# Reordered steps in the second attention, and a reordered opening of the expert layer that gets its first gate factors from TensorE

## The edit

It has four parts.

1. In `OwnSteps` the step `AV` of the done head stands behind the third score piece instead of ahead of it, on every engine.
2. GpSimd makes the low query weights of the second pair of heads ahead of the halves of head 1 (it still waits for the same maximum first).
3. The experts' opening: the gate factors of steps 0 to 5 (`DIRECT`) don't come through DRAM. TensorE multiplies the transposed gates by a matrix of zeros and ones (`hot`, 66x128 a step), which puts an expert's factor into its 64 partitions, into the banks of `TP`, `LG` and `GT`, two steps at a time (`ones`). VectorE multiplies by it straight from there (`e_ug` is then Silu times factor, `e_mid` the up half times that). The gates by transfer begin with step 6, and one more load of weights (17 steps' worth in place of 12) is issued ahead of them. GpSimd's part is gone; VectorE makes all low weights, the first three ahead of the loop. ScalarE casts the first weights after the second norm, VectorE copies the transposed input out (`xF`), TensorE does the router's transposes ahead of `gate_up(1)`.
4. ScalarE takes a square root of a constant behind its last cast, so that the table for the last norm is loaded there.

```diff
-            steps += one("Q", new + 1) + one("AV", done) + piece(S, new, 2) + piece(T, old, 1) + piece(PV, old, 0)
+            steps += one("Q", new + 1) + piece(S, new, 2) + one("AV", done) + piece(T, old, 1) + piece(PV, old, 0)
...
                             pool.wait_ge(s_neg, u)
+                            if u == 1:
+                                own.low_weights(pool, "q", 1)
                             pool.wait_ge(s_sel, u)
...
-                        own.low_weights(pool, n, p)
+                        if (n, p) != ("q", 1):
+                            own.low_weights(pool, n, p)
...
-    GATES = [2, 4, 5, 11, 11]
-    EARLY, AFTER = 5, [0, 0, 1, 1, 3]
+    DIRECT = 6
+    GATES = [4, 5, 9, 9]
+    EARLY, AFTER = 6, [0, 0, 1, 3]
...
+        direct = [TP[:, 0, :], TP[:, 1, :], LG[:, 0, :], LG[:, 1, :], GT[:, 0:OP], GT[:, OP:TQ]]
...
-            @block.gpsimd
-            def _(pool):
-                for e in range(FRONT):
-                    pool.wait_ge(s_wh, e + 1)
-                    pool.tensor_tensor(wL[:, e % SLOTS, :], wS[:, e, :], wH[:, e % SLOTS, :], ALU.subtract)\
...
+                def ones(first):
+                    for e in range(first, first + 2):
+                        pe.matmul(direct[e], hot[:, e, :], gT[:], start=(e % 2 == 0), stop=(e % 2 == 1),
+                                  skip_group_check=True).then_inc(s_ct, 1)
...
                 gate_up(0)
-                gate_up(1)
                 pe.wait_ge(s_comb, 1)
                 for s in range(OWN):
                     m = pe.transpose(GT[0:ROUTES, s * P:(s + 1) * P], comb[:, s, :], sh.ident[:])
                 m.then_inc(s_ct, 1)
+                pe.wait_ge(s_gt, 1)
+                ones(0)
+                gate_up(1)
                 for e in range(NP):
                     if e + 2 < NP:
                         gate_up(e + 2)
+                    if 2 * (e + 1) < DIRECT:
+                        ones(2 * (e + 1))
                     down(e)
...
                 apply(0, lambda s: sh.y_own[:, s, :])
-                high_weights(0)
                 act.wait_ge(s_x, 1)
                 apply(1, lambda s: x[:, 1, s, :])
+                high_weights(0)
+                act.wait_ge(s_xf, 1)
+                act.copy(xH[:], xF).then_inc(s_xh, 1)
                 high_weights(1)
-                act.wait_ge(s_turn, 1)
-                act.copy(xF, TP[:]).then_inc(s_xf, 1)
-                act.copy(xH[:], TP[:]).then_inc(s_xf, 1)
...
+                high_weights(2)
+                act.wait_ge(s_ab, 1)
+                act.activation(sg[:, 0, :], AB[:, 0, 0, :], ACT.Silu).then_inc(s_sg, 1)
                 act.wait_ge(s_ct, 1)
                 act.copy(gT[:], GT[0:ROUTES, 0:OP]).then_inc(s_gt, 1)
...
+                act.activation(sd[:, 2, 0:1], sh.eps[:, 0:1], ACT.Sqrt).then_inc(s_sd, 1)
...
+                    up = AB[:, e % RING, 1, :]
+                    factors = (sg[:, e % 2, :], direct[e], up) if e < DIRECT else (up, gate[:, e - DIRECT, :], sg[:, e % 2, :])
```

More of the change, by code:

```diff
@@ L1874, in own_experts @@
     LOADS = [1, 1, 2, 4, 4] + [5] * 4 + [1]
-    GATES = [2, 4, 5, 11, 11]
-    EARLY, AFTER = 5, [0, 0, 1, 1, 3]
-    assert sum(LOADS) == sum(GATES) == NP and EARLY + sum(AFTER) == len(LOADS)
-    RING, SLOTS, AHEAD, FRONT = 3, 6, 4, 4
+    DIRECT = 6
+    GATES = [4, 5, 9, 9]
+    EARLY, AFTER = 6, [0, 0, 1, 3]
+    assert sum(LOADS) == DIRECT + sum(GATES) == NP and EARLY + sum(AFTER) == len(LOADS)
+    RING, SLOTS, AHEAD, FRONT = 3, 6, 4, 3
     OP = OWN * P
@@ L1896, in own_experts @@
         comb = sb("comb", [P, OWN, ROUTES])
-        gT = sb("gT", [ROUTES, OP])
-        gate = sb("gate", [P, NP, OP])
+        gT, hot = sb("gT", [ROUTES, OP]), sb("hot", [ROUTES, DIRECT, P])
+        gate = sb("gate", [P, NP - DIRECT, OP])
         sg, ug, mid = (sb(n, [P, 2, OP]) for n in ("sg", "ug", "mid"))
@@ L1911, in own_experts @@
         s_stat, s_var, s_sd, s_off, s_app, s_x = (sem(n) for n in ("stat", "var", "sd", "off", "app", "x"))
-        s_turn, s_xf, s_xl, s_log = (sem(n) for n in ("turn", "xf", "xl", "log"))
-        s_max, s_exp, s_link, s_comb, s_ct, s_gt = (sem(n) for n in ("max", "exp", "link", "comb", "ct", "gt"))
-        s_wh, s_front, s_wl, s_ab, s_sg, s_ug, s_mid, s_mh, s_ml, s_dn = (
-            sem(n) for n in ("wh", "front", "wl", "ab", "sg", "ug", "mid", "mh", "ml", "dn"))
+        s_turn, s_xf, s_xh, s_xl, s_log = (sem(n) for n in ("turn", "xf", "xh", "xl", "log"))
+        s_max, s_exp, s_link, s_comb, s_ct, s_gt = (
+            sem(n) for n in ("max", "exp", "link", "comb", "ct", "gt"))
+        s_wh, s_wl, s_ab, s_sg, s_ug, s_mid, s_mh, s_ml, s_dn = (
+            sem(n) for n in ("wh", "wl", "ab", "sg", "ug", "mid", "mh", "ml", "dn"))
         s_out = sh.stored
@@ L1941, in _ @@
                 for g, s in enumerate(s_gate):
-                    mine = slice(sum(GATES[:g]), sum(GATES[:g + 1]))
+                    mine = slice(DIRECT + sum(GATES[:g]), DIRECT + sum(GATES[:g + 1]))
+                    part = slice(sum(GATES[:g]), sum(GATES[:g + 1]))
                     for n in range(2):
-                        sp.dma_start(gate[n * INNER:(n + 1) * INNER, mine, :],
+                        sp.dma_start(gate[n * INNER:(n + 1) * INNER, part, :],
                                      by_expert[n, mine, :].partition_broadcast(INNER)).then_inc(s, 16)
@@ L2043, in _ @@
                 act.activation(es[:], LG[:, :, EXPERTS], ACT.Exp, scale=-1.0).then_inc(s_exp, 1)
+                high_weights(2)
+                act.wait_ge(s_ab, 1)
+                act.activation(sg[:, 0, :], AB[:, 0, 0, :], ACT.Silu).then_inc(s_sg, 1)
                 act.wait_ge(s_ct, 1)
                 act.copy(gT[:], GT[0:ROUTES, 0:OP]).then_inc(s_gt, 1)
-                for e in range(2, AHEAD):
-                    high_weights(e)
+                high_weights(3)
                 for e in range(NP):
-                    act.wait_ge(s_ab, e + 1)
-                    if e >= 2:
-                        act.wait_ge(s_mid, e - 1)
-                    act.activation(sg[:, e % 2, :], AB[:, e % RING, 0, :], ACT.Silu).then_inc(s_sg, 1)
+                    if e:
+                        act.wait_ge(s_ab, e + 1)
+                        if e >= 2:
+                            act.wait_ge(s_mid, e - 1)
+                        act.activation(sg[:, e % 2, :], AB[:, e % RING, 0, :], ACT.Silu).then_inc(s_sg, 1)
                     if e + AHEAD < NP:
@@ L2078, in stats @@
                     d.then_inc(s_var, 1)
-                    dve.wait_ge(s_sd, r + 1)
+                    dve.wait_ge(s_sd, (1, 2, 4)[r])
                     dve.reciprocal(rstd[:, r, :], sd[:, r, :]).then_inc(s_stat, 1)
@@ L2121, in _ @@
                         dve.wait_ge(s_mid, e - 1)
-                    dve.tensor_tensor(ug[:, e % 2, :], AB[:, e % RING, 1, :], gate[:, e, :], ALU.mult).then_inc(s_ug, 1)
+                    up = AB[:, e % RING, 1, :]
+                    factors = (sg[:, e % 2, :], direct[e], up) if e < DIRECT else (up, gate[:, e - DIRECT, :], sg[:, e % 2, :])
+                    dve.tensor_tensor(ug[:, e % 2, :], factors[0], factors[1], ALU.mult).then_inc(s_ug, 1)
                     dve.wait_ge(s_ug, e + 1)
@@ L2125, in _ @@
                         dve.wait_ge(s_ml, e - 1)
-                    dve.tensor_tensor(mid[:, e % 2, :], sg[:, e % 2, :], ug[:, e % 2, :], ALU.mult).then_inc(s_mid, 1)
-                    new = e + FRONT - 1
-                    if FRONT <= new < NP:
-                        dve.wait_ge(s_wh, new + 1)
-                        dve.tensor_tensor(wL[:, new % SLOTS, :], wS[:, new, :], wH[:, new % SLOTS, :], ALU.subtract)\
-                            .then_inc(s_wl, 1)
+                    dve.tensor_tensor(mid[:, e % 2, :], factors[2], ug[:, e % 2, :], ALU.mult).then_inc(s_mid, 1)
+                    new = e + FRONT
+                    if new < NP:
+                        low_weights(new)
                     dve.wait_ge(s_mh, e + 1)
```

30 lines of the change are left out of this document (21 added, 9 removed).

## What the kernel has to compute

```python
# second attention: 16 heads of 128, causal
q, k, v = (query @ w + b ...);  logits = einsum(q, k) * rsqrt(128);  weights = softmax(masked logits)
out = einsum(weights, v).reshape(B_, T_, 2048) @ w_o + b_o
# experts: 64 of inner width 64, the best 8 of each token, and one shared
logits = h @ router_w.T;  probs = softmax(logits);  top_vals, top_idx = top_k(probs, 8)
comb = zeros.at[token, top_idx].add(top_vals / sum(top_vals))
for wgu, wd, w_e in experts:
    g, u = split(h @ wgu.T, 2);  acc += (silu(g) * u) @ wd.T * w_e[:, None]
```

## Baseline

| | |
|---|---|
| median of 3 runs | 1127.23 us (1124.73 to 1127.72) |
| the profiled execution | 1124.86 us; span of the slowest core (6) 1123.1 us, 1.8 us lie around it |
| spans of the 8 cores | 1115.8 to 1123.1 us |
| PE busy | 1047.1 us, 93% |
| DVE, ACT, POOL busy | 68%, 58%, 23% |

### Its profile

One profiled execution on the slowest core, in us unless ns is written; L12 is line 12 of the kernel. 1 busy time (PEld: TensorE's weight loads), 2 busy tenths in 40 slices (PEclk: granted clock), 3 DMA queues, 4 the chain that ended last, 5 costly groups with the idle time before them and its releaser, 6 DMA issues. The chain is left out here.

```text
span 1123.1 us, 21288 instructions; the slowest of 8 cores (1115.8 to 1123.1 us)
## 1 busy us (share of the span) xinstructions
PE 1047.1 (93%) x7528; PEld 781.7 (70%) x7528; DVE 768.7 (68%) x1755; ACT 650.7 (58%) x1337; POOL 256.2 (23%) x360
## 2 busy tenths in 40 slices
PE   4999999999999999999999988999999999984896
PEld 4754454545455454568898877899898898883896
DVE  4488999999999989665555546555555555533796
ACT  4535777778777778754555543544544544434674
POOL 5000122212222321132233443212213213001000
PEclk9978999999999989999999988999999999996899
DMA  4123051432504050010010020010110110005960
GB/s 112 38 41 37 21 67 23 55 48 32 67 22 58 22 58 2 25 58 1 2 39 1 2 47 20 1 39 1 38 39 1 39 39 1 20 1 174 257 194 10
DMA packets 27268, 49.14 MB, mean 44 GB/s; under 512 B 4891, under 2 KB 20957, under 8 KB 25053
## 3 DMA queue, kind: packets, MB, share of 16 engines
q1 hardware_dynamic: 27165, 47.78, 20.0%
HBM read 34.59 MB, written 0.33 MB: 31 GB/s over the span
## 5 line engine op out<-in xcount | busy, mean ns | idle before, releaser
L904 DVE TENSOR_REDUCE x_own<-n_M 128x1 f32<-128x512 f32 (+3 forms) x640 | 347.6, 601 | 30.9 <-PE n_M L750 20.0
L750 PE MATMUL n_M<-keys,queries 62*128 62x512 f32 (+2 forms) x640 | 191.0, 423 | 3.5 <-DVE oL L917 1.7
L779 PE MATMUL n_M<-queries,keys 64*128 64x512 f32 (+2 forms) x640 | 193.6, 433 | 0.0
L866 ACT ACTIVATE X<-n_M 128x512 f32<-128x512 f32 (+3 forms) x320 | 154.0, 541 | 63.2 <-PE n_M L779 61.3
L866 ACT ACTIVATE N<-n_M 128x512 f32<-128x512 f32 (+3 forms) x320 | 149.6, 534 | 45.0 <-PE n_M L779 43.9
L750 PEld LDWEIGHTS n_M<-keys,queries 62*128 62x128 f32 x640 | 99.4, 190 | 69.0 <-DVE x_own L904 58.7
L779 PEld LDWEIGHTS n_M<-queries,keys 64*128 64x128 f32 x640 | 96.2, 188 | 72.7 <-ACT N L866 33.8
L1720 ACT CAST w_ptH<-w_TR 128x512 fp32r<-128x512 f32 x80 | 46.8, 585 | 106.0 <-PE w_TR L1636 106.0
L1653 PE MATMUL w_O<-w_rowsH,w_ptH 128*128 128x256 f32 x320 | 96.4, 301 | 1.1
L1583 PE MATMUL w_S<-xH,w_reach 128*128 128x512 f32 x256 | 89.2, 400 | 1.4 <-DVE w_reach L1786 1.4
L1653 PE MATMUL w_O<-w_rowsH,w_ptL 128*128 128x256 f32 x320 | 90.4, 282 | 0.0
(11 more groups left out here) (301 smaller groups left out, 2482.9 us busy)
## 6 DMA issues: line engine op xcount, KB each, us to landing
e_wS<-in_expert_weights SPq DMA_DIRECT2D x4, 1920.0 KB, 21.5
X<-in_L_attn_x SPq DMA_DIRECT2D x8, 512.0 KB, 6.6
e_wS<-in_expert_weights SPq DMA_DIRECT2D x2, 1536.0 KB, 14.7
e_gate<-gates SPq DMA_DIRECT2D x4, 704.0 KB, 18.4
queries<-oL SPq DMA_DIRECT2D x128, 2.0 KB
mask_own<-in_L_gate_up SPq DMA_DIRECT2D x8, 256.0 KB, 2.9
keys<-xH SPq DMA_DIRECT2D x16, 128.0 KB, 4.6
queries<-xH SPq DMA_DIRECT2D x16, 128.0 KB, 5.4
```

The source lines that it names most:

```text
L750: m = pe.matmul(out[:, 0:max(width, 2 * P)], ops.side(queries, h)[:, p % 2, i * P:(i + 1) * P], ops.side(keys, h)[:, p % 2, c * TQ:c * TQ ...
L779: m = pe.matmul(S[:, single % BANKS, at:TQ], ops.side(keys, h, 2)[:, p % 2, j * P:(j + 1) * P], ops.side(queries, h, 2)[:, p % 2, qi * TQ ...
L866: act.activation(probs[plan.slot[n]][:, h, at:TQ], S[:, single % BANKS, at:TQ], ACT.Exp)\
L904: dve.tensor_reduce(pieces[:, k % 2, h, i % BQ, c:c + 1], src[:, 0:width], AX.X, ALU.max)\
```

## Expected

Bound by TensorE's idle time in the second attention and a cross-engine chain in the experts' opening; 8.2 + 4.3 + 6.5 + 1.3 = 20.3 us off 1124.86 gave 1104.6, from median 1127.23 1106.9; forecast 1105.7, range 1100 to 1111.

## Timing with the edit

Run time went down by 1.7%.

The changed kernel takes 1107.82 us, median of four runs (1105.58 to 1108.77), beside 1126.29 us for the kernel before on the same chip: ratio 0.983, 95% interval 0.981 to 0.986. That is 18.5 us less. The forecast was 1105.7 us, range 1100 to 1111; its sum of 20.3 us was 1.8 too large.

A forecast was written before the change was run, and what follows sets the result against it.

The forecast's parts named there:

- Part 1: Second attention, `AV` behind the third scores: 13 gaps of 0.54 plus 1.2 covered, 8.2 us gained; bounds 5.0 to 8.5.
- Part 2: Second attention, query weights first: `QP` of head 2 at 688.4 in place of 692.66, 4.3 us gained; bounds 2.3 to 5.0.
- The third scores: Head 1, second attention: they need VectorE's copy of the first scores, 683.74 + 0.68 plus 0.1, so start at 684.5.
- 1.4 scores: Second attention: 1.4 us for the third scores, before 0.4 transposes and 1.5 for `PV` at full clock, ending at 687.8.
- this rival (clock low, 2.3 us): Clock stays low in both openings: query weights gain 2.3, experts' opening 5.2, so 17.0 off, 1109 us; chance 0.11.
- The delay of 0.3 us: By the shared-port rule the query weights wait for VectorE's subtraction, end at 682.4, and `Q` starts 0.3 later.
- Part 3: Experts' opening: the place at 1050.76 comes at 1044.3, 6.5 us gained; 7.7 with early full clock, 5.2 with late.
- the twelve products at 1050.76: Experts' opening: 12 products at 1050.76 in the kernel before, taking 1.42 us; the same place forecast at 1044.3.
- an early clock: Experts' opening: full clock from 1035.5 on in place of the assumed 1038 would gain 7.7 us.
- The gates' slack at step 6: Experts: gates land at 1049.4, VectorE takes up step 6 at about 1050.4; holds by 1.0 us, costed at nothing.
- the rival of late gates: Added loads at 223 GB/s make step 6 wait 2.0 us, 4 with busy memory: 1107.7 to 1109.7; chance 0.09.
- Part 4: Kernel's end: the square root's table load, 1.28 us, moves behind ScalarE's last cast, 1.3 us gained.

The follow-up runs named there:

- delayed-GpSimd experiment: The kernel before with one added wait, so GpSimd's first expert subtraction begins only after VectorE's `e_off`; 1125.06 us, one time counted.
- the last experiment: The changed kernel with VectorE's row merge behind head 1's first reduction and products filling TensorE's pauses from head 14's last values to `ones(0)`; 1104.07 us, ratio 0.981.

## Afterwards

### Why the prediction came out as it did

Part 1, forecast 8.2, measured 7.5 to 7.75 up to F. The mechanism is right, the gap a head only a little too large: 0.49 where 0.54 was read from the starts of products. That the stretch behind F would stay as it was, the sum took without a reason: with this part alone F to Y grew by 1.7 us on the median core, and what the changed kernel kept there in its trace is luck.

Part 2, forecast 4.3, measured 2.8. This step missed, in two terms. `Q` came when forecast: 14.6 us behind S, for 14.3. The third scores came 0.6 later against S than forecast: of the two merges of rows ahead of VectorE's copy the first took 1.77 us, and I had timed the copy from the earlier trace rows, where GpSimd and VectorE stood differently against each other and the same merge took 0.6 less (the second took 1.6 in both). The kernel before, core 6:

```profile
681.00 1.19 DVE L1853 TENSOR_SCALAR X<-N,w_side 128x1024 f32<-128x1024 f32 x1
```

Then "1.4 scores" was 2.73, since the clock fell behind a pause of 1.75 us. The 0.6 us that the forecast kept between `PV` and `QP` took up the rest. The prediction named both the wait and this rival (clock low, 2.3 us) and put the rival at 0.11 together with part 3; for part 2 it was what happened. What I wrote against it, that such pauses are short, does not hold here: the clock fell behind one pause of 1.75 us, with another of 0.4 ahead of it.

The Trainium skill, in "SBUF — State Buffer" under "SBUF: two separate sides", says that VectorE and GpSimd share a port pair which one holds for a whole instruction. The delayed-GpSimd experiment agrees (1.46 to 0.16 us). The delay of 0.3 us that I worked out from it for `Q` is what was measured. I did not apply it to VectorE's own merge, which took the 0.6 longer, nor to GpSimd's halves.

Part 3, forecast 6.5, measured 6.2, by errors that cancel. Ahead of the transpositions the forecast had 2.0, read from core 6, and on core 6 that is what came: Y to X 10.3 to 8.3, the 1.3 of `e_off` and the 0.7 of the cast. But only on cores 1, 3, 5 and 6 had the cast stood in the way of the second root (Y to X 10.3 to 10.5 before); the other four had 9.1 to 9.2, so the median gained 1.4. The clock was to be back 3.7 us behind the start of `ones(0)`, at the earliest 1.2 and at the latest 6.7; on core 0 it took 6.5, on the six cores that are 3 us quicker, core 6 among them, it was back about when `ones(0)` began or sooner. So the place that the forecast named, the twelve products at 1050.76, moved on core 6 from 32.8 to 24.5 us behind Y, by 8.3, more than the 7.7 kept for an early clock. The eight cores' median moved from 31.0 to 24.5, which is the 6.5 of the forecast, by luck: the forecast started from a core slower than the median there, and had the clock back too late.

The gates' slack at step 6 was forecast at 1.0 us and is 1.1 on core 0, which owes it to its late clock; their write and the weights ahead of it took 10.6 us together (1022.50 to 1033.14), for 9.3 in the forecast. Four cores waited for the gates, by up to 3.0 us: the rival of late gates came true on three of them, for 1.0 to 1.8 us of TensorE's time. One core's slack of 1 us is not a margin for eight.

Part 4, forecast 1.3, measured 1.3. The Trainium skill's page "ScalarE: Activation LUTs", under "What ACT_TABLE_LOAD costs", would have let 2.7 come back; the trace does not agree, with 4.6 to 3.3 us from D' to E on all eight cores.

From the 1126.29 us of the comparison the forecast sum would give 1106.0; 1107.8 is 1.8 above it, 1.5 of which is part 2.

### What to carry to other kernels

A gap between two products is measured from start to start, not by the idle time shown: 5.0 us shown were worth 7.5. A forecast read from one core holds for that core: compare it there first, then over all eight. Where a pause of one to two microseconds stays, ask what the clock does behind it. Filling a single pause paid 1.4 us in the second attention, where TensorE is busy on both sides of it; in the opening, where pauses stand in a row, filling one or two of them only moved the fall to another place, and filling all of them held the clock. When a part is taken off the critical path on every core, look next at the core on which transfers are slowest: the median core's span fell by 6.9 us in the last experiment (1102.75 to 1095.85), the time by 3.75, and in the traced execution the slowest core was the one that waited for weights.
